# Causal linear attention in chunks of 64 tokens on smaller tiles of the array, the output projection in split fp32r, and half of the x1 write on ScalarE

**Trace summary.** How to read it: one execution, slowest core, us unless ns; L and a number is a source line. 1 busy time by engine, 2 the same in 40 slices (tenths; PEclk the granted TensorE clock), 3 DMA queues, 4 the chain that set the end, 5 groups by cost and what they waited for, 6 DMA issues and landing times. The chain is left out here.

```text
span 978.2 us, 20908 instructions
## 1 busy us (share of the span) xinstructions
PE 849.4 (87%) x8080; PEld 715.5 (73%) x8080; DVE 600.2 (61%) x1563; ACT 347.0 (35%) x783; POOL 264.3 (27%) x236
## 2 busy tenths in 40 slices
PE   5998998998989989989896885999999999999940
PEld 4776776776767767767675665999899899999940
DVE  2557667766776667567765770565456545654955
ACT  3333332333223323333231331354345434443334
POOL 5200060240410602305105345333233323322220
PEclk9999998998999989989998897999999999999975
DMA  9701121120120111201204116336324633425379
GB/s 316 228 23 45 44 69 44 43 71 21 57 74 21 67 43 41 69 21 59 74 2 156 44 53 182 43 89 158 87 24 105 167 58 73 97 48 158 59 204 333
DMA packets 77839, 87.35 MB, mean 89 GB/s; under 512 B 6766, under 2 KB 73620, under 8 KB 77792
## 3 DMA queue, kind: packets, MB, share of 16 engines
q1 hardware_dynamic: 62432, 69.35, 21.7%
q0 software_dynamic: 15360, 17.35, 9.6%
HBM read 43.52 MB, written 52.04 MB: 98 GB/s over the span
## 5 line engine op out<-in xcount | busy, mean ns | idle before, releaser
L472 POOL DMA_INDIRECT slots<-x1g,idx_g x128 | 126.3, 987 | 421.8 <-issue 305.5
L994 DVE TENSOR_TENSOR s_sb<-bS,cmask 128x512 f32<-128x512 f32 x256 | 158.6, 681 | 50.8 <-PE bS L752 50.8
L518 POOL DMA_INDIRECT sums<-y,to x64 | 110.8, 1732 | 238.4 <-ACT y L638 213.8
L630 ACT ACTIVATE hid<-bS 128x512 f32<-128x512 f32 x128 | 76.1, 598 | 99.2 <-PE bS L699 91.8
L697 PE MATMUL bS<-inT_hi,w_lo 128*128 128x512 f32 x256 | 102.5, 401 | 6.9 <-ACT hid L630 6.9
L699 PE MATMUL bS<-inT_hi,w_hi 128*128 128x512 f32 x256 | 101.8, 398 | 0.0
L698 PE MATMUL bS<-inT_lo,w_hi 128*128 128x512 f32 x256 | 101.7, 397 | 0.0
L1177 DVE CAST hid_hi<-hid 128x512 fp32r<-128x512 f32 x128 | 55.8, 436 | 70.2 <-ACT hid L630 69.4
L791 PE MATMUL bB<-wo,yT 128*128 128x264 f32 x256 | 81.7, 445 | 18.6 <-ACT x_sb L556 17.8
L1179 DVE TENSOR_TENSOR hid_lo<-hid,hid_hi 128x512 fp32r<-128x512 f32 x128 | 89.0, 695 | 4.4
L752 PE MATMUL bS<-q_exp,kT 32*128 32x256 f32 x1024 | 74.1, 403 | 8.2 <-ACT qT L546 5.3
(11 more groups left out here) (156 smaller groups left out, 1848.7 us busy)
## 6 DMA issues: line engine op xcount, KB each, us to landing
slots<-rows SPq DMA_DIRECT2D x16, 544.0 KB, 9.6
rows<-slots SPq DMA_DIRECT2D x16, 544.0 KB, 5.6
x_sb<-in_L_attn_X SPq DMA_DIRECT2D x16, 512.0 KB, 3.4
w_raw<-in_L_ffn_wi SPq DMA_DIRECT2D x8, 1024.0 KB, 7.0
w_raw<-in_L_ffn_wo SPq DMA_DIRECT2D x8, 1024.0 KB, 6.0
sums<-x1g SPq DMA_DIRECT2D x16, 512.0 KB, 2.8
x<-sums SPq DMA_DIRECT2D x5, 1024.0 KB, 6.2
out<-x SPq DMA_DIRECT2D x5, 1024.0 KB, 11.2
```

What stands on the lines that cost most here:

```text
L472: pool.indirect_dma_start(slots, bass.IndirectOffsetOnAxis(ap=idx_g[:, j:j + 1], axis=0), x1g[:, half * TPS + t, :], None, bounds_check=la ...
L518: pool.indirect_dma_start(sums, bass.IndirectOffsetOnAxis(ap=to[k % 2][:, j:j + 1], axis=0), y[k % 2][:, j, :], None, compute_op=ALU.add). ...
L630: act.activation(hid[f % 2][:, :], bH[f % 2], ACT.Gelu_apprx_tanh).then_inc(gelu_done, 1)
L994: dve.tensor_tensor(s_sb[:, h, 2 * half:2 * half + 2, :, :], bS[half][:, :, h * D:(h + 1) * D].rearrange("p i (j q) -> p i j q", j=2), cma ...
```

**Starting point.**

- median of 3 runs: 971.1 us (970.8 to 976.36)
- the profiled execution: time, span: 979.94 us, 978.2 us
- busy over the span: PE, PEld, DVE, ACT, POOL: 87%, 73%, 61%, 35%, 27%
- mean granted clock of TensorE: 0.942
- 200 to 300 us: busy PE, PEld, DVE, ACT, POOL: 88.79, 70.54, 67.23, 32.35, 22.41 us
- mask product s_sb<-bS,cmask, 128x512, x256: 158.6 us busy, 681 ns each
- projection bB<-wo,yT, 128x264, x256 passes: 81.7 us busy, 445 ns each
- y out of PSUM (yT<-bY, ScalarE), 128x256: 389 ns each
- x1g<-r,n_mean,n_rstd (VectorE), 128x256: 407 ns each

**Computes.**

```python
def attn(X, Wq, Wk, Wv, Wo):                  # H = 16 heads, d = 16
    Q, K, V = ((X @ W).reshape(B, L, H, d) for W in (Wq, Wk, Wv))
    W = jnp.cumsum(jnp.einsum('blhd,blhe->blhde', K, V), axis=1)
    return jnp.einsum('blhd,blhde->blhe', Q, W).reshape(B, L, D) @ Wo

x = layernorm(x + attn(x, Wq, Wk, Wv, Wo))    # "x1" below
# ffn: softmax router, top 2 of 8 experts, capacity 128 per group and expert,
#      gelu(expert_in @ wi) @ wo, weighted by the probability
x = layernorm(x + ffn(x, w_router, wi, wo))
```

**Modification.**

- Scores, values and the mask product are done for chunks of 64 tokens: each tile of 128 has two chunks, and only pairs in the same chunk are scored. Scores are 16 matmuls on 32x64 tiles of the array, values 32 matmuls on 64x32 tiles; the masked scores are half as many (two products of 128x512 in place of four).
- The state is kept for each chunk: k v^T of each chunk is computed in 16 matmuls on 64x32 tiles into a compact form (32 columns for each half of the width), VectorE adds it to two running sums in SBUF (`new_state`), and GpSimd spreads each sum to the wide, masked form (`widen_state`) that `past` reads. `past` now runs for both chunks, and for the second chunk in the first tile of a sequence too. The state matmuls are made for the next tile, ahead of past and values of the present one.
- The projection with Wo is in split fp32r: ScalarE copies the high half of y, VectorE computes the low half (`y_lo`), and six fp32r matmuls take the place of two in float32. It writes to a bank of the scores, no longer to the bank of v. The query products change their bank from bA to bB.
- x1 of the second sequence of a group is written by ScalarE (`write_x1` there) in place of VectorE. The last two tiles' scatters of a group are moved into the next group.
- The transposes of x and the split of the next sequence's x stand earlier in the tile with t = 1.

```diff
 def scores(s, p, t):
     ...
     for h in range(KD):
-        for i in range(4):
-            strip = slice(32 * i, 32 * i + 32)
-            ins = pe.matmul(bS[i // 2][:, i % 2, h * D:(h + 1) * D], kT[strip, h, :],
-                            q_exp[p][strip, h, :, t * P:(t + 1) * P], start=True, stop=True)
+        for c in range(2):
+            for i in range(4):
+                strip, keys = slice(32 * i, 32 * i + 32), slice(C * c, C * c + C)
+                ins = pe.matmul(bS[i // 2][keys, i % 2, h * P:(h + 1) * P].rearrange("p (j q) -> p j q", j=2),
+                                kT[strip, h, keys], q_exp[p][strip, h, :, t * P + C * c:t * P + C * c + C],
+                                start=True, stop=True)
 def past(s, p, t):
-    pe.wait_ge(st_done, (TPS - 1) * s + t)
-    for h in range(KD):
-        for i in range(4):
-            strip = slice(32 * i, 32 * i + 32)
-            pe.matmul(bY[strip, h * P:(h + 1) * P], state[:, h, strip], qT[p][:, h, t * P:(t + 1) * P],
-                      start=(h == 0), stop=False, skip_group_check=True)
+    pe.wait_ge(st_done[1], tile + 1)
+    if t > 0:
+        pe.wait_ge(st_done[0], (TPS - 1) * s + t)
+    for c in range(0 if t > 0 else 1, 2):
+        for h in range(KD):
+            for i in range(4):
+                strip = slice(32 * i, 32 * i + 32)
+                pe.matmul(bY[strip, c, h * C:(h + 1) * C], state[c][t % 2][:, h, strip],
+                          qT[p][:, h, t * P + C * c:t * P + C * c + C],
+                          start=(h == 0), stop=False, skip_group_check=True)
 def values(s, t):
     for h in range(KD):
-        pe.wait_ge(s_done, 4 * tile + 2 * h + 2)
         for j in range(2):
             for i in range(4):
-                ins = pe.matmul(bY[32 * i:32 * i + 32, h * P:(h + 1) * P],
-                                v_pad[t % 2][:, 4 * h + i, 2 * j:2 * j + 2, :].rearrange("p a b -> p (a b)"),
-                                s_sb[:, h, i, j, :], ...)
+                for c in range(2):
+                    keys = slice(C * c, C * c + C)
+                    ins = pe.matmul(bY[32 * i:32 * i + 32, c, h * C:(h + 1) * C],
+                                    v_pad[t % 2][keys, 4 * h + i, 2 * j:2 * j + 2, :].rearrange("p a b -> p (a b)"),
+                                    s_sb[keys, i, h, j, :], ...)
-def add_to_state(s, t):
-    for h in range(KD):
-        ins = pe.matmul(bSt[:, h * P:(h + 1) * P].rearrange("p (a b c) -> p a b c", b=2, c=HD),
-                        k_nat[t % 2][:, h * P:(h + 1) * P], v_pad[t % 2][:, 4 * h:4 * h + 4, ::3, :],
-                        start=(t == 0 and h == 0), stop=(t == TPS - 2), skip_group_check=True)
+def keys_values(s, t):
+    for h in range(KD):
+        for i in range(4):
+            for c in range(2):
+                strip, keys = slice(32 * i, 32 * i + 32), slice(C * c, C * c + C)
+                ins = pe.matmul(bS[1][strip, c, h * 32:(h + 1) * 32].rearrange("p (b d) -> p b d", d=HD),
+                                k_nat[t % 2][keys, h * P + 32 * i:h * P + 32 * i + 32],
+                                v_pad[t % 2][keys, 4 * h + i, ::3, :], start=True, stop=True, skip_group_check=True)
     ins.then_inc(st_ps, 1)
-def project(tile):
+def project(tile, bank):
     pe.wait_ge(y_out, tile + 1)
     for h in range(KD):
-        ins = pe.matmul(bB[:, 0:D + E], yT[:, h, :], wo[:, h, :], start=(h == 0), stop=(h == KD - 1))
+        ins = three(bank[:, 0:D + E], yT_hi[:, h, :], yT_lo[:, h, :], wo_hi[:, h, :], wo_lo[:, h, :],
+                    h == 0, h == KD - 1)
# the order of TensorE in one tile
+    if not (first(g) and p == 0 and t < 2):
+        pe.wait_ge(resid, tile - 1)
+    pe.wait_ge(kv_out[1], tile + 1)
+    if t < TPS - 1:
+        pe.wait_ge(kv_out[0], (TPS - 1) * s + t + 1)
     scores(s, p, t)
     ...
     new_keys(next_s, next_p, next_t)
     ...
     new_values(next_s, next_p, next_t)
     turn_keys(next_s, next_t)
     pe.wait_ge(v_done, tile + 2)
+    if t == 1 and more:
+        turn_x(s + 1, 1 - p, 0)
+    pe.wait_ge(s_done, 2 * tile + 2)
-    project(tile - 1)
+    project(tile - 1, bS[0][:, 0, :])
+    if t == 1 and more:
+        pe.wait_ge(kt_done, tile + 2)
+        turn_x(s + 1, 1 - p, 1)
     if t >= 2 and more:
-        pe.wait_ge(kt_done, tile + 2)
         queries(s + 1, 1 - p, t - 2)
     ...
+    keys_values(next_s, next_t)
+    pe.wait_ge(y_out, tile)
     past(s, p, t)
     values(s, t)
-    if t == 1 and more:
-        pe.wait_ge(resid, tile)
-        turn_x(s + 1, 1 - p, 0)
-        pe.wait_ge(kt_done, tile + 2)
-        turn_x(s + 1, 1 - p, 1)
-    if t < TPS - 1:
-        add_to_state(s, t)
# VectorE
-def causal(s, t, h):
+def causal(s, t):
     for half in range(2):
-        dve.tensor_tensor(s_sb[:, h, 2 * half:2 * half + 2, :, :], bS[half][:, :, h * D:(h + 1) * D]..., cmask..., ALU.mult)
+        dve.tensor_tensor(s_sb[:, 2 * half:2 * half + 2, :, :, :]..., bS[half][:, :, 0:D]..., cmask_c..., ALU.mult)
+def new_state(s, t):
+    new = [bS[1][:, c, 0:KD * 32].rearrange("p (h d) -> p h d", h=KD) for c in range(2)]
+    if t == 0:
+        dve.tensor_copy(sums_kv[1][:, :, :], new[0]).then_inc(kv_out[1], 1)
+    else:
+        dve.wait_ge(kv_out[0], (TPS - 1) * s + t)
+        dve.tensor_tensor(sums_kv[1][:, :, :], sums_kv[0][:, :, :], new[0], ALU.add).then_inc(kv_out[1], 1)
+    if t < TPS - 1:
+        dve.wait_ge(kv_out[1], tile + 1)
+        dve.tensor_tensor(sums_kv[0][:, :, :], sums_kv[1][:, :, :], new[1], ALU.add).then_inc(kv_out[0], 1)
+def y_lo(s, t):
+    dve.wait_ge(y_hi, tile + 1)
+    dve.tensor_tensor(yT_lo..., bY[:, :, 0:P]..., f32(yT_hi)..., ALU.subtract).then_inc(y_out, 1)
# the order of VectorE in one tile
-    causal(s, t, 0)
-    causal(s, t, 1)
+    causal(s, t)
     residual(...)
+    new_state(s, t + 1)
     ...                      # norm and routing steps, x_lo for t == 1
-    keep_state(s, t)
+    y_lo(s, t)
# GpSimd, for each tile, ahead of the scatters
+def widen_state(s, t, c):
+    pool.wait_ge(kv_out[c], n)
+    pool.wait_ge(y_ps, tile - 1)
+    pool.tensor_tensor(state[c][t % 2]..., sums_kv[c]..., hmask..., ALU.mult).then_inc(st_done[c], 1)
# ScalarE, one group of 1024 tokens later
+def write_x1(g, tiles):
+    act.wait_ge(shift1_done, g + 1)
+    for t in tiles:
+        act.activation(x1g[:, TPS + t, 0:D], r[1][:, t, 0:D], ACT.Identity, bias=norm1_shift[:, t:t + 1],
+                       scale=norm[1].rstd[:, t:t + 1]).then_inc(x1_done[1], 1)
```

More of the change, by code:

```diff
@@ L19 @@
 P = 128
+C = P // 2
 SEQS, L, D = 16, 512, 256
@@ L205, in layer @@
         kT = att.sb("kT", [P, KD, P])
-        s_sb = att.sb("s_sb", [P, KD, 4, 2, P])
-        state = att.sb("state", [P, KD, P])
-        yT = att.sb("yT", [P, KD, P])
+        s_sb = att.sb("s_sb", [P, 4, KD, 2, C])
+        sums_kv = [att.sb(f"sums_kv{c}", [P, KD, 32]) for c in range(2)]
+        state = [[att.sb(f"state{c}{i}", [P, KD, P]) for i in range(2)] for c in range(2)]
+        yT_hi, yT_lo = att.sb("yT_hi", [P, KD, P], F32R), att.sb("yT_lo", [P, KD, P], F32R)
     hid_hi, hid_lo = m.sb("hid_hi", [P, FT, 512], F32R), m.sb("hid_lo", [P, FT, 512], F32R)
@@ L225, in layer @@
     bS = [m.bank(f"bS{half}", 2) for half in range(2)]
-    bY, bSt = m.bank("bY"), m.bank("bSt")
-    bH, bR, bO = [bS[0][:, k, :] for k in range(2)], [bS[1][:, k, :] for k in range(2)], [bY, bSt]
+    bY = m.bank("bY", 2)
+    bH, bR, bO = [bS[0][:, k, :] for k in range(2)], [bS[1][:, k, :] for k in range(2)], [bY[:, k, :] for k in range(2)]
     w_ld, wr_ld, wo_ld = [m.sem(f"w_ld{n}") for n in range(3)], m.sem("wr_ld"), m.sem("wo_ld")
@@ L244, in layer @@
     s_ps, s_done = m.sem("s_ps"), m.sem("s_done")
-    y_ps, y_out = m.sem("y_ps"), m.sem("y_out")
-    st_ps, st_done = m.sem("st_ps"), m.sem("st_done")
+    y_ps, y_hi, y_out = m.sem("y_ps"), m.sem("y_hi"), m.sem("y_out")
+    st_ps, kv_out, st_done = m.sem("st_ps"), [m.sem(f"kv_out{c}") for c in range(2)], [m.sem(f"st_done{c}") for c in range(2)]
+    wo_hi_done = m.sem("wo_hi_done")
     o_ps, resid = m.sem("o_ps"), m.sem("resid")
-    x1_done = m.sem("x1_done")
+    x1_done = [m.sem(f"x1_done{half}") for half in range(SPG)]
+    shift1_done = m.sem("shift1_done")
     shift_done, exp_done = m.sem("shift_done"), m.sem("exp_done")
@@ L467, in scatter @@
             pool.wait_ge(idx_done, g + 1)
+            pool.wait_ge(x1_done[half], TPS * (g + 1))
             pool.sem_inc(pool_past, 1)
@@ L474, in scatter @@
                         bounds_check=last_slot, oob_is_err=False).then_inc(sc_done[half], 16)
+        def widen_state(s, t, c):
+            tile = TPS * s + t
+            n = (TPS - 1) * s + t if c == 0 else tile + 1
+            pool.wait_ge(kv_out[c], n)
+            if not (isinstance(tile, int) and tile < 2):
+                pool.wait_ge(y_ps, tile - 1)
+            pool.tensor_tensor(state[c][t % 2][:, :, :].rearrange("p h (i d) -> p h i d", i=4),
+                               sums_kv[c][:, :, :].unsqueeze(2).broadcast_to([P, KD, 4, 32]),
```

(149 more changed lines are left out.)

47 lines of the change are left out of this document (24 added, 23 removed).

**Outcome.** New time over old: 1.0336, so slower.

The changed kernel took 1007.37 us (median of 4 runs, 1003.89 to 1009.38) against 973.73 us before: 1.0336 times as long, 95% interval 1.0281 to 1.0392. The forecast was 933 us. Some executions are disturbed and take longer at a lower granted clock; intervals and ratios in this text leave them out, medians of a single kernel do not.

What follows compares the result with a forecast made beforehand. TensorE was taken to bound the attention stage; bursts some 0.9 us less per tile, 0.3 us given back to the projection's wait, net 0.6 us x 64 tiles = 38 us: 933 us, range 900 to 1000 us.

Steps and rivals of the forecast that it cites:

- TensorE bounds the stage: Attention stage: a tile of 128 tokens takes about 8.0 us, with TensorE busy 89% of it.
- The sizes of the bursts: TensorE's small matmuls: scores about 0.55 us, values 0.6, past 0.5, state sum 0.4; some 0.9 us less per tile in sum.
- Values: Burst of values matmuls on TensorE: to fall from 1.01 us to about 0.6 us if the array fills.
- The split projection: Projection on TensorE: six fp32r matmuls in place of four float32 passes, about 0.1 us less.
- one more change of the tile shape: TensorE in a tile: an extra switch of the array's tile shape, costing about 0.15 us.
- The rival that was given for a slower kernel: Tiled bursts: passes fed every 26 ns or so, 1.1 us more per tile, near 1035 us; slower by over 1%: 0.23.
- the projection would wait for the mask product: Tiles with query copies or routing: low half of y delays the mask, waits 0.5 to 2 us; 0.3 us per tile taken.
- the wait for the low half of x: TensorE before the change: 1.8 us per sequence, 14.1 us in eight waits; to shrink, replaced by the projection's wait.
- The sum: Whole kernel: net 0.6 us x 64 tiles = 38 us saved, giving 933 us.

**Why the forecast was wrong.**

The main cause of the slower kernel is the length of TensorE's loop body: 30 of the 34 us by which it is slower than the kernel before. The forecast costed TensorE's instructions only while they run, and put bringing them in at nothing. The smaller tiles need twice the instructions for the same work: 93 KB of them for a group of 8 tiles became about 187 KB. The shorter body was held, with no instruction packet in 200 us of the loop; the longer one was fetched again in each iteration (39 packets in the same 200 us), and at each jump back TensorE waited up to 4.67 us, then again in the middle of bursts, and then ran for some microseconds at a granted clock of 0.50 to 0.61. With TensorE's loop written out, so with no jump and the same instructions in the same order, the changed kernel took 977.5 us in place of 1007.4 us. The kernel before, with nothing changed but two groups in one loop body, lost about 10 us; with its loop written out it won 3 us.

The second cause is that GpSimd's share of the work was taken as free. The forecast has no term for the spreading of the state sums on GpSimd. It has a tile's time to spare there, and TensorE is not seen to wait for it. But its 112 products of 737 ns hold VectorE up. Timeline of the changed kernel, POOL and DVE:

```profile
326.52 0.72 POOL L491 TENSOR_TENSOR state<-sums_kv,hmask 128x256 f32<-128x256 f32 x1 [5.45 <-DVE sums_kv L1068]
326.61 0.65 DVE L89 TENSOR_TENSOR n_mean<-n_stats 128x4 f32<-128x4 f32 x1
327.19 0.15 DVE L90 TENSOR_TENSOR n_diff<-n_stats 128x4 f32<-128x4 f32 x1
```

An operation on 4 columns that takes about 160 ns ends at 327.26 us, 0.02 us after GpSimd's product. VectorE's next operations, the low half of y and the mask product among them, move back by that, and the projection waits for the mask product: 31.7 us in 380 us with these products, 15.1 us without. Leaving the products out took the kernel with the loop written out from 977.5 to 949.1 us, and a product that nobody reads brought it back to 974.6 us. The Trainium skill, "SBUF — State Buffer", section "Who interferes with whom", says that VectorE's second pair of SBUF ports is shared with GpSimd under an exclusive lock, and that a VectorE instruction with both inputs in SBUF contends with a GpSimd instruction that reads SBUF. The trace agrees for n_mean, n_diff and n_tmp, which read two SBUF operands. Operations with one SBUF tensor and scalars grew too: x1g<-r from 413 to 588 ns, n_rstd<-n_ve from 174 to 346 ns.

The steps of the forecast one by one:

- That TensorE bounds the stage was right before the change. After it, TensorE is idle more: 291.2 us busy of 380 (100 to 480 us), where it was 341.1.
- The sizes of the bursts were partly wrong. The forecast had scores at 0.55 us, values at 0.6, past at 0.5 and the state sum at 0.4; measured were 0.63, a median of 0.94 (0.78 at best), 0.59 and 0.29. Values is the term that was mis-sized most: 64 passes ran at 12 ns each at best and 15 at the median, not at 9, and won about 0.05 us a tile in place of 0.4. Its length varies without a wait in it, even at a full granted clock, as here with the spreading left out:

```profile
307.08 1.14 PE L824 MATMUL bY<-s_sb,v_pad 64*32 64x64 f32 x64
308.15 0.69 PE L797 MATMUL bS<-q_exp,kT 32*64 32x128 f32 x32
```

  Why values takes 0.78 us in one tile and 1.07 us in another was not tested. The split projection was forecast 0.1 us shorter and took 0.83 us, where 0.80 us stood before. The 0.15 us put down for one more change of the tile shape rested on no row, and is not seen by itself: the last full-size pass ahead of the tiled bursts takes 0.33 us to the next start, 0.32 us before. Together, averaged over the tiles of a sequence, these bursts won about 0.45 us a tile in place of 0.9: 0.45 us at scores, 0.17 at the state sum and 0.05 at values, less 0.19 at past and 0.03 at the projection.
- The rival that was given for a slower kernel, passes fed only every 26 ns, did not come true: 32 passes of the state sum started in 0.29 us, 9 ns each. (Its own sum, 971.1 us and 1.1 us for each of 64 tiles, gives 1041 us and not 1035.) The kernel ended on that rival's side for another reason, which the forecast did not have.
- That the projection would wait for the mask product behind the low half of y was right. Its size, 0.3 us per tile more than the wait for the low half of x that it replaces, was met, but by a cause that the forecast did not have. In 380 us the changed kernel with its loop written out waited 31.7 us for the mask, where the kernel before waited 18.5 us for x: 13.2 us over about 48 tiles, 0.27 us each. Without the GpSimd products it was 15.1 us, less than what it replaces. With the projection back in float32 the changed kernel written out took 968.2 us, 9 us less, so the split cost more than it won.
- The sum: 933 us, plus 28 us for the GpSimd products, plus 30 us for the jump, makes 991 us; the last 16 us are those by which 949 us, the time without both, is above the forecast. The bursts alone won 0.45 us x 64 = 29 us less than forecast, 22 us of it in values. That only 16 us are missing is luck: the 19 us that the forecast gave for the wait for the mask did not come about in that kernel. The stage also began some 2 to 3 us later in the kernels written out (first scores at 24.6 us in the changed kernel, 22.3 us in the kernel before). The other terms were not separated.

**What to carry to other kernels.**

When matmuls are split into smaller tiles, count the instructions of the loop body as well as the columns: a gap marked "issue" at the first instruction behind a jump, or in the middle of a burst without a wait, with packets on the instruction queue inside the loop, says that the body is fetched anew, and writing the loop out shows what that costs. Work moved to an idle GpSimd is not free while VectorE is busy with operands in SBUF: look for VectorE operations that end when GpSimd's do, and for small ones whose mean has grown several times. Then ask what waits for VectorE at that time.

**What the runs showed of the hardware.**

- A TensorE loop body of about 93 KB of instructions ran without a fetch; bodies of about 187 KB were fetched again in every iteration, in packets of 16.4 KB. A jump back to such a body cost about 5 us in the kernel before with two groups in the body, of which 3.08 us was the gap and the rest came with a granted clock of 0.50 over the next 6 us. In the changed kernel it cost 7.5 us (30 us for four jumps).
- In straight code the same stream of 36 packets in 200 us (a packet every 5.6 us) came with gaps marked "issue" of at most 0.9 us at scores and 0.8 us at values, 10.4 us together in 380 us. That they are waits for instructions was not tested.
- Matmul passes on tiles of 64x32 with 32 columns started 9 ns apart over 32 of them, those with 64 columns 12 ns apart at best and 15 ns at the median over 64.
- GpSimd products of 740 ns lengthened single VectorE operations of about 160 to 185 ns to about 650 ns on average, and the x1 product of 413 ns to 588 to 618 ns on average.
